# The second MLP of a two-block transformer: each token goes only through its two chosen experts, in 14 groups of 384 rows

### What is the reference?

```python
xf = xn.reshape(-1, C)                                   # 2048 x 288
gate_logits = xf @ w_gate                                # 4 experts
topk_logits, topk_idx = jax.lax.top_k(gate_logits, TOP_K)   # TOP_K = 2
gates = jax.nn.softmax(topk_logits, axis=-1)
cw = jnp.sum(jax.nn.one_hot(topk_idx, NUM_EXPERTS, dtype=xf.dtype) * gates[..., None], axis=1)
hmid = jax.nn.gelu(jnp.einsum('tc,ech->eth', xf, w1) + b1[:, None, :], approximate=True)
eo = jnp.einsum('eth,ehc->etc', hmid, w2) + b2[:, None, :]
moe = jnp.einsum('te,etc->tc', cw, eo).reshape(B, N, C)
return x + g_mlp[:, None, :] * moe
```

### What was edited?

In the second block `mlp` is replaced by `sparse_mlp`. It routes all tokens first. For each tile of 128 tokens two indirect DMAs on GpSimd's queue scatter its normalised rows to a buffer `xr` in DRAM, one for each chosen expert; each row has 581 numbers (the row, its gates, four weights and its token's number). In `xr` each expert has a region of 2304 rows, which the first MLP fills with blank rows beforehand. A table says which expert and which rows each of 14 groups takes; the number of groups is fixed, and it is enough for any routing. Each group loads its 384 rows and the weights of its expert, transposes the rows on TensorE, splits them and the weights, and computes up, gelu and down on 384 columns. The result is weighed and gated on VectorE, and three indirect DMAs add its rows to `acc` in DRAM, which holds a copy of X. At the end `acc` is copied to the output. The high parts of the weights are made on ScalarE, the low parts on GpSimd. The sums for the gate use unsplit weights.

The functions that are left out here (normalising, ranking, prefix sums for the places, the table) are all new small steps ahead of the first group.

```diff
+GT = 3
+GROUP = GT * P
+GSTEPS = -(-T * P // GROUP)
+NGROUPS = 1 + (2 * T * P + 3 * (GROUP - 1)) // GROUP
+REGION = GSTEPS * GROUP
+XR_ROWS = 4 * REGION + GROUP
+ROW = 2 * C + 5
+RUNS = [(0, 4), (4, 8), (8, NHC)]
+NPIECES = 3 + len(RUNS)
...
@@ -1282,7 +1295,13 @@
                                      ).then_inc(there, 16)
             if ahead:
                 ahead.load(sp)
+                sp.wait_ge(blank_done, 2)
+                for k in range(GT):
+                    sp.dma_start(S["xr"].rearrange("(j k p) w -> k p j w", p=P, k=GT)[k],
+                                 blank[:, k:k + 1, :].to_broadcast([P, XR_ROWS // GROUP, ROW])
+                                 ).then_inc(blank_out, 16)
                 ahead.wait_biases(sp)
+                sp.wait_ge(blank_out, 16 * GT)
...
             if ahead:
+                pool.memset(blank[:, :, :], 0.0).then_inc(blank_done, 1)
+                pool.wait_ge(blank_done, 1)
+                pool.iota(blank[:, :, ROW - 1:ROW].bitcast(I32), [[P, GT], [1, 1]], base=T * P,
+                          channel_multiplier=1).then_inc(blank_done, 1)
...
+def sparse_mlp(nc, sem, sb, pb, L, S):
...
+        raw = t("raw", [P, 3, HID])
+        xg = t("xg", [P, 2, GT, ROW])
+        XS = t("XS", [P, 2, 5, GROUP], F32R)
+        HHI = t("HHI", [P, 3, GROUP], F32R)
+        HLO = t("HLO", [P, 3, GROUP], F32R)
+        y = t("y", [P, 2, GT, C])
+        b1 = t("b1", [P, 2, NHC])
+        b2 = t("b2", [P, 2, C])
+
...
+
+        ps_t = pb(ctx, f"ps_t{l}", [P, 2, 512], F32)
+        ps_h = pb(ctx, f"ps_h{l}", [P, 3, 512], F32)
...
+        @block.sync
+        def _(sp):
+            def weights(g, expert, pieces):
+
+                for n in pieces:
+                    m = g * NPIECES + n
+                    if m >= 3:
+                        sp.wait_ge(split_done, m - 2)
+                    stage, there = raw[:, m % 3, :], raw_in[m % 3]
+                    if n < 2:
+                        sp.dma_start(stage, w1_rows[bass.ds(expert * C + P * n, P), :]).then_inc(there, 16)
+                    elif n == 2:
+                        for r in range(3):
+                            sp.dma_start(stage[CR * r:CR * r + CR, :],
+                                         w1_rows[bass.ds(expert * C + 2 * P, CR), :]).then_inc(there, 16)
+                    else:
+                        a, z = RUNS[n - 3]
+                        sp.dma_start(stage[:, 0:C * (z - a)].rearrange("p (k n) -> p k n", n=C),
+                                     w2_rows[bass.ds(expert * HID + P * a, P * (z - a)), :]
+                                     .rearrange("(k p) n -> p k n", p=P)).then_inc(there, 16)
+
+            def group_rows(g, expert):
+
+                if g >= 2:
+                    sp.wait_ge(y_done, GT * (g - 1))
+                    sp.wait_ge(gelu_done, NHC * (g - 1))
+                first = sp.value_load(table_int[0:1, 1, g:g + 1], min_val=0, max_val=XR_ROWS - GROUP)
+                sp.dma_start(xg[:, g % 2, :, :],
+                             xr[bass.ds(first, GROUP), :].rearrange("(k p) w -> p k w", p=P)
+                             ).then_inc(xg_in[g % 2], 16)
+                sp.dma_start(b1[:, g % 2, :], b1_cols[bass.ds(expert * P, P), :]).then_inc(bias_in[g % 2], 16)
+                sp.dma_start(b2[:, g % 2, :],
+                             L["b2"][bass.ds(expert, 1), :].rearrange("a c -> (a c)").partition_broadcast(P)
+                             ).then_inc(bias_in[g % 2], 16)
+
...
+                         S["b1T"][l][:, :].rearrange("p (e k) -> p e k", k=NHC)).then_inc(b1_out, 16)
+            sp.dma_start(acc[0:T * P, :].rearrange("(t p) c -> p t c", p=P), X[:, :, :]).then_inc(acc_in, 16)
+            weights(0, 0, range(NPIECES))
+            sp.wait_ge(b1_out, 16)
+            for slot in range(2):
+                sp.wait_ge(scattered[slot], 16 * T)
+            sp.wait_ge(table_done, 1)
+            group_rows(0, 0)
+            for g in range(NGROUPS):
+                if g + 1 < NGROUPS:
+                    expert = expert_of(g + 1)
+                    weights(g + 1, expert, range(0, 3))
+                    group_rows(g + 1, expert)
+                    weights(g + 1, expert, range(3, NPIECES))
+            sp.wait_ge(added, 16 * GT * NGROUPS)
+            sp.dma_start(L["out"].rearrange("b n c -> (b n) c"), acc[0:T * P, :]).then_inc(out_done, 16)
+            sp.wait_ge(out_done, 16)
...
+            def scatter(b):
+
+                pool.wait_ge(token_done, b + 1)
+                pool.wait_ge(mod_done, b + 1)
+                pool.wait_ge(gate_done, b + 1)
+                pool.wait_ge(cw_done, b + 1)
+                pool.wait_ge(place_done, b + 1)
+                for i in range(TB):
+                    for r in range(2):
+                        at = bass.IndirectOffsetOnAxis(ap=place_idx[:, TB * b + i, r:r + 1], axis=0)
+                        pool.indirect_dma_start(xr, at, rows[b % 2][:, i, :], None).then_inc(scattered[b % 2], 16)
+
+            def split_lo(g, n):
+                m = g * NPIECES + n
+                _, _, lo_src, lo_hi, lo = piece(g, n)
+                pool.wait_ge(hi_split, m + 1)
+                pool.wait_ge(split_done, m)
+                if n == 2 and g >= 3:
+                    pool.wait_ge(added, 16 * GT * (g - 2))
+                pool.tensor_tensor(lo, lo_src, f(lo_hi), ALU.subtract).then_inc(split_done, 1)
+
+            def add_rows(g):
+
+                pool.wait_ge(added, 16 * GT * g)
+                for k in range(GT):
+                    pool.wait_ge(y_done, GT * g + k + 1)
+                    at = bass.IndirectOffsetOnAxis(ap=token_idx[:, g % 2, k:k + 1], axis=0)
+                    pool.indirect_dma_start(acc, at, y[:, g % 2, k, :], None, compute_op=ALU.add
+                                            ).then_inc(added, 16)
+
+            constants()
+            tokens(0)
+            tokens(1)
+            coefficients(1, slice(TB, T))
+            for b in range(B):
+                scatter(b)
+                if b + 2 < B:
+                    tokens(b + 2)
+                for n in (2 * b, 2 * b + 1):
+                    if n < NPIECES:
+                        split_lo(0, n)
+            pool.wait_ge(acc_in, 16)
+            for g in range(NGROUPS):
+                if g + 1 < NGROUPS:
+                    for n in range(NPIECES):
+                        split_lo(g + 1, n)
+                        if n == 3 and g >= 1:
+                            add_rows(g - 1)
+                elif g >= 1:
+                    add_rows(g - 1)
+            add_rows(NGROUPS - 1)
...
+            def split_hi(g, n):
+                m = g * NPIECES + n
+                hi_src, hi = piece(g, n)[0:2]
+                act.wait_ge(raw_in[m % 3], landed(g, n))
+                if g == 1:
+                    for slot in range(2):
+                        act.wait_ge(scattered[slot], 16 * T)
+                if g >= 2:
+                    if n < 3:
+                        act.wait_ge(h_full, NHC * (g - 1))
+                    else:
+                        act.wait_ge(y_full, GT * (g - 1))
+                act.activation(hi, hi_src, ACT.Copy).then_inc(hi_split, 1)
...
+            def gelu(g, c):
+                n = g * NHC + c
+                if c == 0:
+                    act.wait_ge(bias_in[g % 2], 32 * (g // 2 + 1))
+                act.wait_ge(h_full, n + 1)
+                act.activation(ps_h[:, n % 3, 0:GROUP], ps_h[:, n % 3, 0:GROUP], ACT.Gelu_apprx_tanh,
+                               bias=b1[:, g % 2, c:c + 1]).then_inc(gelu_done, 1)
...
+            x_hi(0)
+            for g in range(NGROUPS):
+                for c in range(NHC):
+                    gelu(g, c)
+                    if g + 1 < NGROUPS:
+                        if c in (1, 2, 3, 5, 6, 7):
+                            split_hi(g + 1, (1, 2, 3, 5, 6, 7).index(c))
+                        if c == 6:
+                            x_hi(g + 1)
+
...
+            def split_h(g, c):
+                n = g * NHC + c
+                dve.wait_ge(gelu_done, n + 1)
+                if c >= 3:
+                    dve.wait_ge(h_used, 8 * g + c - 2)
+                elif c == 2 and g >= 1:
+                    dve.wait_ge(y_full, GT * g)
+                elif g >= 1:
+                    dve.wait_ge(h_used, 8 * g - 1 + c)
+                dve.tensor_copy(HHI[:, n % 3, :], ps_h[:, n % 3, 0:GROUP]).then_inc(h_hi, 1)
+                dve.wait_ge(h_hi, n + 1)
+                dve.tensor_tensor(HLO[:, n % 3, :], ps_h[:, n % 3, 0:GROUP], f(HHI[:, n % 3, :]),
+                                  ALU.subtract).then_inc(h_lo, 1)
+
+            def add_bias(g):
+
+                for k in range(GT):
+                    dve.wait_ge(y_full, GT * g + k + 1)
+                    dve.tensor_tensor(y[:, g % 2, k, :], ps_y[:, k, 0:C], b2[:, g % 2, :], ALU.add
+                                      ).then_inc(y_free, 1)
+
+            def weigh(g):
+
```

(110 more changed lines are left out.)

419 lines of the change are left out of this document (added).

### Where does the old version spend its time?

The page is one execution under the profiler, slowest core; times in us unless marked ns, Lnnn a source line. Parts: engine busy times, 40 slices in busy tenths (PEclk is TensorE's granted clock), DMA queues, the critical chain, the costliest instruction groups (busy, mean ns, idle before and its releaser), DMA issues. The chain is left out here.

```text
span 1626.3 us, 20482 instructions
## 1 busy us (share of the span) xinstructions
PE 1349.4 (83%) x7033; PEld 983.9 (60%) x7033; DVE 956.3 (59%) x1722; ACT 613.7 (38%) x1046; POOL 483.5 (30%) x304
## 2 busy tenths in 40 slices
PE   6468788888784899569888898758889999999997
PEld 1335454454343788446455454437878999999996
DVE  2747667576555754446666676537665574664443
ACT  1225454554463332214555555545322222222221
POOL 3405326154010622420001001013443472653323
PEclk9659889899896999769999998987999999999999
DMA  7031120211203000121121302011000000000000
GB/s 225 21 66 23 27 63 3 65 22 24 65 2 109 19 1 1 45 54 35 41 50 24 67 16 53 21 44 59 26 19 30 26 19 28 26 18 0 15 15 29
DMA packets 36257, 60.73 MB, mean 37 GB/s; under 512 B 4611, under 2 KB 19060, under 8 KB 36190
## 3 DMA queue, kind: packets, MB, share of 16 engines
q1 hardware_dynamic: 36190, 59.87, 14.2%
HBM read 28.67 MB, written 2.41 MB: 19 GB/s over the span
## 5 line engine op out<-in xcount | busy, mean ns | idle before, releaser
L841 DVE TENSOR_REDUCE neg_max_a<-ps_max 128x1 f32<-128x512 f32 x512 | 324.9, 683 | 115.7 <-PE ps_max L488 114.6
L674 ACT ACTIVATE probs_a<-ps_ring 128x512 f32<-128x512 f32 x512 | 283.5, 596 | 238.7 <-PE ps_ring L498 233.2
L1626 PE MATMUL ps_h<-XS_m,W_m 128*128 (+3 forms) x1260 | 322.1, 401 | 4.9 <-DVE W_m L1476 4.9
L1642 PE MATMUL ps_y<-W_m,HHI_m 128*128 128x288 f32 x1440 | 301.3, 303 | 18.9 <-DVE HLO_m L1548 18.9
L498 PE MATMUL ps_ring<-STK 96*128 96x512 f32 x512 | 248.0, 487 | 55.1 <-DMA STK<-neg_max_rows_a 37.2
L1408 ACT ACTIVATE G_m<-ps_h,b1T 128x512 f32<-128x512 f32 x180 | 123.7, 690 | 437.0 <-PE ps_h L1626 435.1
L1642 PEld LDWEIGHTS ps_y<-W_m,HHI_m 128*128 128x128 f32 x1440 | 245.8, 195 | 34.5 <-DVE HLO_m L1548 16.1
L1546 DVE CAST HHI_m<-G_m 128x512 fp32r<-128x512 f32 x180 | 137.7, 765 | 217.4 <-ACT G_m L1408 216.3
L1626 PEld LDWEIGHTS ps_h<-XS_m,W_m 128*128 128x128 f32 (+1 forms) x1260 | 234.6, 193 | 48.7 <-issue 5.3
L488 PE MATMUL ps_max<-STK 96*128 96x512 f32 x512 | 232.4, 465 | 0.4
L498 PEld LDWEIGHTS ps_ring<-STK 96*128 96x128 f32 x512 | 106.4, 209 | 202.7 <-ACT probs_a L674 126.5
(11 more groups left out here) (172 smaller groups left out, 1277.0 us busy)
## 6 DMA issues: line engine op xcount, KB each, us to landing
STK<-src_a SPq DMA_DIRECT2D x192, 144.0 KB
raw_m<-in_L_cond_w SPq DMA_DIRECT2D x18, 576.0 KB, 3.9
X<-in_x SPq DMA_DIRECT2D x1, 2304.0 KB, 16.2
gates<-mod_rows SPq DMA_DIRECT2D x4, 576.0 KB, 5.1
out<-X SPq DMA_DIRECT2D x4, 576.0 KB, 3.0
raw_m<-in_L_cond_w SPq DMA_DIRECT2D x14, 144.0 KB, 2.5
wm_s<-in_L_cond_w_mod SPq DMA_DIRECT2D x1, 1728.0 KB
wm_s<-in_L_cond_w_adaln SPq DMA_DIRECT2D x1, 1728.0 KB
```

Of the source, the lines that this page charges most:

```text
L674: act.activation(probs[:, i % 2, j, :], ps_ring[:, n % RING, :], ACT.Exp, scale=SCALE).then_inc(ring_done, 1)
L841: dve.reduce_max(neg_max[:, (n % HG) * TB + n // HG:(n % HG) * TB + n // HG + 1], ps_max[:, n % MAX_RING, :], AX, negate=True).then_inc(ma ...
L1626: mm = pe.matmul(ps_h[:, c % 3, :], W1[e % n_slots][0:r, w, P * c:P * c + P], XS[0:r, x, bass.ds(b * NB, NB)], start=(m == 0), stop=(m == ...
L1642: mm = pe.matmul(ps_y[:, k, 0:C], h[:, c % 3, cols], w2[:, w, c, :], start=(c == 0 and m == 0), stop=(c == NHC - 1 and m == 2))
```

### How long did it take before?

| | |
|---|---|
| time, median of 3 runs (lowest to highest) | 1625.09 us (1618.72 to 1629.52) |
| the profiled execution: its time, its span | 1628.1 us, 1626.3 us |
| busy: TensorE matmuls, TensorE weight loads | 83%, 60% of the span |
| busy: VectorE, ScalarE, GpSimd | 59%, 38%, 30% of the span |
| mean granted clock of TensorE | 0.897 of full speed |
| DMA | 60.73 MB, mean 37 GB/s |

### What was predicted before the run?

TensorE was taken to bound the second MLP, with GpSimd and load chains close behind. Groups 371, start 100 and tail 27 us sum to 498 against 536 after the attention, giving 1588 us, range 1545 to 1655.

### Did it help?

Run time went up by 4.2%.

The kernel with the change takes 1691.62 us (median of 4 runs, 1683.7 to 1695.8) against 1622.21 us for the kernel before (4 runs). The ratio is 1.0416, with a 95% interval of 1.036 to 1.0472: the change makes the kernel 4% slower.

What follows compares the result with a forecast made beforehand.

Steps and rivals of the forecast that it cites:

- three terms: In the second MLP: 371 us for 14 groups, about 100 us for the start, about 27 us for the tail.
- one term: The groups of the second MLP: 14 at 26.5 us each, 371 us, 91 less than before.
- the rival cause: In the second MLP's groups: weight-load bytes or GpSimd's low-part splits are the limit; period 34 us, total within 1% of 1690.
- columns and spacing: TensorE in the second MLP's groups: 384-column matmuls every 175 ns, 288-column ones every 133; 63 and 81 a group, 21.8 us.

### Why was the prediction wrong?

It forecast 1588 us (1545 to 1655), faster than the 1622.21 us before; the kernel took 1691.62 us, 4% slower. The sum of its three terms missed by 98 us, and 82 of them are one term.

**The main cause: in each group the load queue put second-layer weights behind rows that had to wait.** The forecast took 26.5 us for a group, by adding up what TensorE, GpSimd and the DMA do in it and allowing a little for their chains; measured were 453.3 us for 14 groups, 32.4 each, with a steady period of 34.3. The work itself had been sized well. The forecast spaced 384-column matmuls 175 ns and 288-column ones 133 apart, so seven and nine of them, a chunk, make 2.42 us; in the trace chunks at full clock follow each other every 2.42 us. What failed is the step from these durations to 26.5 us. The forecast counted 24.3 us of TensorE's work in a group and left 2.2 us for all waits; between 1300 and 1600 us TensorE stood still for 78 of 300 us, 8.9 in a period. The forecast asked how long each chain is and not in which order the queue issues it. The queue gives the next group's first-layer weights, then its rows, then its second-layer weights. The rows wait until VectorE has weighed the last group's result, because there are two row buffers; the weights behind them don't need that wait, and get it. ScalarE meets the missing piece between two gelus and stops for up to 10.2 us a group (86 us between 1300 and 1600 us), and TensorE runs out of work. With these two lines of the queue exchanged, and the same bytes and splits, the kernel took 1615.96 us against 1623.15 before, 75 us less than the change as it was made and no longer slower. With a third row buffer in place of the exchange it took 1606.9 us, with 26.9 us a group, close to the forecast's 26.5. So neither the 14 loads of the weights nor GpSimd's splits made the kernel slower: they were the rival cause, and they are the same in these two runs as in the change as it was made.

**GpSimd made the wait longer, as far as the trace shows.** The three weighing operations of a group take 1.37 us at the end of the kernel, where GpSimd is idle, and 6.33 us in the groups, where they stand beside GpSimd's low-part splits of 2.8 us each (timeline: start us, us, engine, line):

```profile
1409.59 6.33 DVE L2289 SCALAR_TENSOR_TENSOR y_m<-y_m,weight_m,xg_m 128x288 f32<-128x288 f32 x3
...
1663.63 1.37 DVE L2289 SCALAR_TENSOR_TENSOR y_m<-y_m,weight_m,xg_m 128x288 f32<-128x288 f32 x3
```

Of the 27 weighing operations between 1300 and 1600 us the shortest takes 0.51 us and the median 2.92, a split's length. The forecast had seen that a cast waited for GpSimd in the kernel before (777 ns mean) and expected it again; but that cast now reads PSUM and is steady at 551 ns (543 to 559). The weighing reads both its operands from SBUF. The Trainium skill, page "SBUF — State Buffer", section "Who interferes with whom", says that a VectorE instruction with two SBUF inputs contends with a GpSimd instruction that reads SBUF, and that what they contend for is an exclusive lock. The trace agrees: the low-part subtraction of the gelu's result, with one operand in PSUM, has a mean of 557 ns and takes no longer beside a split (0.56 us at 1409.11 us, with a split running, and 0.56 us at 1405.41, with none), and the weighing has a mean of 2070 ns. With either of the two edits above the weighing stayed at 6.3 us; it no longer held up the second-layer weights. No run took the splits away from the weighing, so how much shorter the wait would be without them is not shown.

**The start: 123.8 us for a forecast of 100.** The forecast had put a scatter at 1.2 us, and it is 1.27 (0.97 and 0.30 between two), so 32 make 41 us. What it had not seen is again a wait in order: VectorE modulates batch 2 ahead of ranking batch 1, and the modulation waits for the scatter of batch 0, whose buffer it takes. That held VectorE twice, 22.2 us in all. With a third buffer for the scattered rows the start fell to 108.3 us and the kernel to 1678.11 us. The remaining 108 us against 21.6 before are the price of routing everything first; how it divides among scatters, splits and routing was not tried apart.

**What was right.** TensorE set the end in the kernel before; columns and spacing were right; the blank rows hide behind the first MLP; the tail is 18.8 us, below the forecast's 27. The forecast also named a slower outcome, with a chance of 0.18: 31 us a group and 120 us at the start for 1673 us. Its numbers came near (32.4 and 123.8), but not for its reason: it wanted dearer scatters and a dearer chain of loads and splits, and a scatter cost what had been put down for it, while the same loads and splits went through in 26.9 us a group without the wait. With both waits removed the kernel took 1592.69 us, 1.8% faster than before and 5 us from the forecast. That it is so near is partly luck: the start was 8 us over its term and the tail 8 under, and the groups, at 376.2 us, 5 over.

**What stays open.** Without the wait a group still takes 26.9 us, where the forecast counted 24.3 for TensorE. Its 2.5 us for the nine transposes stood on no row; in the trace they are busy 1.7 us a group (15.1 us for 81). In the run with the third row buffer TensorE waits 16.0 us between 1300 and 1540 us for VectorE's split of the gelu's result, which stands behind the weighing, and its mean granted clock there is 0.94. Whether the weighing beside GpSimd is the rest of it was not tried.

### What carries over to other kernels?

When a stage is forecast from durations, write down for every in-order queue what stands ahead of what, and which wait each item inherits from its neighbour; busy shares and bytes show neither. An item that doesn't need a wait should be issued ahead of one that does, or the buffer that is waited for should get one copy more: either edit was worth 75 to 85 us here. Splitting dense work into groups chosen at run time saves columns (502 to 376 us at best), but its routing stands ahead of the first group (108 us against 22), so the saving must first pay for that.

### What did the runs show of the hardware?

- The blank rows, from 384 rows in SBUF to DRAM, ran at 383 GB/s for 20 us and 331 over the next 40, in which they ended; the forecast had reckoned with the 222 GB/s of the attention's loads. TensorE was busy beside it much as before (15.23 us of the 20 against 16.62, and 38.09 of the 40 against 38.08), and the attention ended no later.
- Six comparisons of 128x4 on VectorE take 0.54 us, and 5.18 us beside two GpSimd splits (6.37 us): two of the six last until a split ends, 2.39 and 2.57 us, and the others take 0.15.
- After a stall TensorE's granted clock is down. TensorE waited 6.09 us until 1429.18 us; the granted clock was 0.64 from 1430 to 1433, so at the lower of its two levels (1.2 and 2.4 GHz) for most of it, and 1.00 from 1433 to 1437. Seven 384-column matmuls take 2.24 us at this group's begin and 1.22 later, so a stall costs more than its own length; the mean clock between 1300 and 1540 us was 0.88 with the queue's wait and 0.96 with the second-layer weights ahead of the rows.
